# A gated attention layer in two stages: the order table of TensorE's steps laid out anew, with the products with V in pairs

### Which function is being tuned?

```python
# x: (16, 512, 256), ctx_1024: (16, 1601, 256); 16 heads of 16 columns in both attentions
x = x + tanh(g_xattn) * attention(layernorm(x), ctx_1024, ctx_1024, Wq.., Wk.., Wv.., Wo..)
x = x + tanh(g_ffn) * self_attention(layernorm(x), weights mixed from 2 of 8 experts)

def attention(query, key, value, ...):
    q = _proj_heads(query, Wq, bq) * (1.0 / math.sqrt(D))
    k = _proj_heads(key, Wk, bk)
    v = _proj_heads(value, Wv, bv)
    scores = jnp.einsum('bhqd,bhkd->bhqk', q, k)
    attn = jax.nn.softmax(scores, axis=-1)
    out = jnp.einsum('bhqk,bhkd->bhqd', attn, v)
    ...
    return out @ Wo.T + bo

# in the second stage the weights of each batch element depend on that element:
pooled = hidden_states.mean(axis=1)
logits = relu(pooled @ gw1.T + gb1) @ gw2.T + gb2
top_vals, top_idx = jax.lax.top_k(logits, 2)
gates = jax.nn.softmax(top_vals, axis=-1)
```

### Which lines change?

Both strings of `ORDER` are replaced; no function is touched. The table holds the same steps, each kind in the same succession, interleaved differently and with new banks. In the cross stage the 52 `p` stood in 45 places (38 single, 7 pairs) and now stand in 28 (24 pairs, 4 single). In the expert stage the 16 `p` stood in 12 places (8 single, 4 pairs) and now stand in 8 pairs. The `q`, `k`, `v`, `O`, `X`, `a`, `o` and `M` steps move too: in the cross stage they stood next to one another more often before (`M6 o1 k2`, `M5 k2 a1`, `M4 O2 X0`, `o3 v4`) than after (`O3 M2`, the rest between `x` and `s` steps). Removing the words without work on TensorE (`h`, `r`, `t`, `c`), the runs of such steps (one or more of them in succession, ended by an `x`, `s` or `p`) go from 18 to 29 for a batch element of the cross stage, and from 14 to 16 in the expert stage.

```diff
 ORDER = {
     True: """
-        x62 x51 q3 x20 s54 x61 q3 x20 s54 s16 s23 x50 p p x61 x02 h s34 k5 x14 s06 x32 p s01 s46 x53 p x10 s42
-        x63 p x10 s52 s46 p x53 s12 x04 k6 x03 s12 s45 x60 p r s13 s26 s54 x01 p x02 s36 x15 p x20 s46 s31 p x52
...
-        s46 x50 s21 p x46 r s53 s20 s14 x65 p p x02 s36 s15 x40 v3 M6 x24 s51 x30 p p x65 s34 x21 v0 s56 s42 s13
-        x05 p s04
+        s06 x24 p p h x21 s63 x45 q0 s31 x45 s26 q0 x64 s51 s32 s06 x54 p x53 s12 x04 s65 o1 x32 s60 x45 p p x02
+        s63 x14 k5 x61 s03 x45 s62 x01 p p x42 s50 x16 k3 x52 r s14 s60 s53 x12 p p x61 s50 M2 x36 s54 x10 p p
...
+        s64 s02 x35 p p x64 r s03 s12 s56 s04 O3 M2 s61 x50 x34 p p s32 s06 x51 v4 x23 s05 x16 p p x21 s35 s04
+        x62 v3 x51
     """,
     False: """
-        p p x13 x54 s02 w6 w1 h s20 x35 o4 q6 x23 s50 x41 p x25 s63 s40 q1 r s46 x50 s23 p x45 x12 x60 k3 M5 t
-        k4 x12 s03 p x65 s40 p h x31 s24 s50 x63 w2 s16 r s45 s03 x21 p p s64 x53 x20 a1 a6 o5 s31 x46 M2 x30 p
-        p x65 x14 x32 h O0 O5 r s61 s24 s30 o6 v5 M1 x36 x40 v2 X3 x61 x45 X0 w2 H0 s31 l6 s04 s53 p s02 s45 s31
-        p p x20 x54 s13 p h g2 s61 s30 c s52 x46 p x14 s30 s56 s21 r p x04 x35 o6 M2
+        p p x12 s43 s05 x16 w4 h s31 x02 s56 q4 t s25 x13 x06 q4 w1 x03 s52 s46 o1 k5 r x20 x31 s64 k5 M2 x64
+        x03 p p x41 x56 p p s31 x50 x42 a6 a3 r s15 s06 s34 O1 h s62 x53 s40 o1 w6 x35 s42 x10 p p x45 x62 s31
+        O0 M1 x53 x42 x60 p p s41 s23 s65 r v4 s10 x32 x65 v4 h s06 x35 s21 x40 X6 X3 x21 s45 o6 H3 M0 x42 s51
+        l3 p p s40 s26 s15 p p s40 x26 h w1 g5 s03 s24 s56 c x01 r p p s41 x26 x35 o0 M4
     """,
 }
```

More of the change, by code:

```diff
@@ L70 @@
     True: """
-        x62 x51 q3 x20 s54 x61 q3 x20 s54 s16 s23 x50 p p x61 x02 h s34 k5 x14 s06 x32 p s01 s46 x53 p x10 s42
-        x63 p x10 s52 s46 p x53 s12 x04 k6 x03 s12 s45 x60 p r s13 s26 s54 x01 p x02 s36 x15 p x20 s46 s31 p x52
-        s04 x36 p p x15 s23 x40 M6 o1 k2 x40 x53 s61 k2 x45 s06 s13 x24 p x52 s60 s34 s15 x26 p x32 s40 s61 x35
-        p h x43 s20 x65 p x14 s30 x26 p s15 s04 x32 p x63 s51 x04 k2 x30 s45 s16 x23 p x04 s51 r s32 s06 x45 p
-        a1 x23 s40 s65 x21 p s20 x34 x16 M5 k2 a1 s03 s45 x26 p x21 s03 x64 p s15 x23 s60 p x52 x16 s43 k0 o2
@@ L81 @@
-        x05 p s04
+        s06 x24 p p h x21 s63 x45 q0 s31 x45 s26 q0 x64 s51 s32 s06 x54 p x53 s12 x04 s65 o1 x32 s60 x45 p p x02
+        s63 x14 k5 x61 s03 x45 s62 x01 p p x42 s50 x16 k3 x52 r s14 s60 s53 x12 p p x61 s50 M2 x36 s54 x10 p p
+        x32 s61 s45 x30 k6 x40 s51 x23 t a6 s45 s10 s26 x34 p p s52 x06 s31 x45 s02 x63 p p h x50 s26 s43 s15
+        x02 p x64 s03 x12 k5 x61 s04 x23 a5 s60 s14 x25 p p x23 s41 s65 x02 o4 s31 s60 x25 p p x03 s51 s64 s20
+        k5 s13 x60 x24 p p x03 r s12 s46 s05 x31 k2 x40 x65 s31 p p s06 x35 s14 x02 k3 x61 s45 M0 x23 s46 x15 p
@@ new lines @@
+        p s21 x04 s63 s25 s10 x46 p p x12 h s43 s05 x16 p x32 s14 x56 s30 x12 v5 s60 x13 s42 s65 x10 x34 p p x21
+        s56 x34 v0 s26 x54 x13 v0 s21 x65 x43 p p x65 x21 s40 r v3 s21 s50 x46 p p x50 s34 s61 x52 M3 s40 x56
+        x12 p p x61 s35 s02 x46 v3 s02 x16 s54 s03 s21 x65 p p x24 s60 s13 x25 o6 s40 x12 p p x60 h s34 s21 x65
+        p x06 s43 s12 x05 v4 x60 s13 x25 O4 x16 s20 x35 p p x21 s43 s65 x20 X4 o1 s26 s30 s45 x21 p p x23 s05 X1
+        s64 s02 x35 p p x64 r s03 s12 s56 s04 O3 M2 s61 x50 x34 p p s32 s06 x51 v4 x23 s05 x16 p p x21 s35 s04
```

### What does the profiler show before the change?

The page is one execution under the profiler, slowest core; times in us unless marked ns, Lnnn a source line. Parts: engine busy times, 40 slices in busy tenths (PEclk is TensorE's granted clock), DMA queues, the critical chain, the costliest instruction groups (busy, mean ns, idle before and its releaser), DMA issues. The chain is left out here.

```text
span 3951.9 us, 93408 instructions
## 1 busy us (share of the span) xinstructions
PE 3744.8 (95%) x27456; PEld 1414.2 (36%) x27456; DVE 3221.2 (82%) x6141; ACT 2799.4 (71%) x5155; POOL 1036.6 (26%) x1419
## 2 busy tenths in 40 slices
PE   4899999999999999999999999998589999999998
PEld 2233333333333333333333333332234444444443
DVE  5888888888888888888888887886278888888885
ACT  1577777777777777777777776777257777777776
POOL 3213122131221312213121231300234444444441
PEclk7899999999999999999999999999789999999999
DMA  6243343344333343343433434320233333333331
GB/s 182 61 107 101 103 97 86 93 107 109 89 97 90 101 116 90 94 100 98 107 100 95 101 86 108 91 54 12 77 109 116 124 115 124 115 123 116 123 111 56
DMA packets 279026, 393.49 MB, mean 100 GB/s; under 512 B 49794, under 2 KB 200834, under 8 KB 278658
## 3 DMA queue, kind: packets, MB, share of 16 engines
q1 hardware_dynamic: 278658, 388.78, 35.6%
HBM read 217.72 MB, written 170.97 MB: 98 GB/s over the span
## 5 line engine op out<-in xcount | busy, mean ns | idle before, releaser
L895 DVE TENSOR_REDUCE cross_mxp<-cross_bank 128x1 f32<-128x512 f32 (+1 forms) x3328 | 2002.6, 664 | 357.4 <-PE cross_bank L592 343.0
L767 ACT ACTIVATE cross_prob<-cross_bank 128x512 f32<-128x512 f32 (+1 forms) x3328 | 1727.4, 603 | 523.3 <-PE cross_bank L651 504.5
L651 PE MATMUL cross_bank<-cross_qst,cross_kst 64*128 64x512 bf16 (+1 forms) x6656 | 909.9, 379 | 9.5 <-ACT cross_prob L767 6.3
L714 PE MATMUL cross_heads<-cross_prob,cross_vp 128*32 128x512 f32 x6656 | 866.3, 605 | 0.5 <-ACT cross_prob L767 0.3
L895 DVE TENSOR_REDUCE expert_mxp<-expert_bank 128x1 f32<-128x512 f32 x1024 | 635.0, 683 | 87.0 <-PE expert_bank L592 78.7
L592 PE MATMUL cross_bank<-cross_kst,cross_qst 64*128 64x512 bf16 (+1 forms) x4096 | 617.3, 338 | 60.0 <-DVE cross_mxp L895 41.4
L767 ACT ACTIVATE expert_prob<-expert_bank 128x512 f32<-128x512 f32 x1024 | 527.9, 611 | 171.3 <-PE expert_bank L651 168.4
L1065 POOL COPY cross_vp<-cross_vs 128x208 f32<-128x208 f32 x256 | 82.2, 367 | 1633.7 <-DVE cross_vs L913 1035.9
L592 PEld LDWEIGHTS cross_bank<-cross_kst,cross_qst 64*128 64x128 bf16 x4096 | 176.6, 94 | 799.4 <-DVE cross_mxp L895 507.2
L651 PEld LDWEIGHTS cross_bank<-cross_qst,cross_kst 64*128 64x128 bf16 (+1 forms) x6656 | 292.4, 96 | 463.5 <-DVE cross_mxp L895 167.9
L651 PE MATMUL expert_bank<-expert_qst,expert_kst 64*128 64x512 bf16 (+1 forms) x2048 | 283.0, 384 | 12.0 <-DVE expert_mxp L895 5.0
(11 more groups left out here) (166 smaller groups left out, 3160.7 us busy)
## 6 DMA issues: line engine op xcount, KB each, us to landing
cross_k<-cross_parts SPq DMA_DIRECT2D x288, 256.0 KB
cross_kst<-cross_k SPq DMA_DIRECT2D x128, 400.2 KB, 6.5
cross_cT<-in_ctxT SPq DMA_DIRECT2D x16, 1601.0 KB, 8.5
cross_kst<-cross_k SPq DMA_DIRECT2D x128, 200.1 KB, 7.5
cross_q<-cross_parts SPq DMA_DIRECT2D x96, 256.0 KB
expert_q<-expert_parts SPq DMA_DIRECT2D x96, 256.0 KB
expert_k<-expert_parts SPq DMA_DIRECT2D x96, 256.0 KB
cross_qst<-cross_q SPq DMA_DIRECT2D x128, 128.0 KB, 3.7
```

The lines of the kernel that those rows point to most:

```text
L651: mm = pe.matmul(psum[banks[e]][0:KR[kt], :], kst[r, g, hp, half, 128 * kt:128 * kt + KR[kt]], qst[r, g, hp, half, :], start=(half == 0), ...
L714: mm = pe.matmul(heads[32 * j:32 * j + 32, :], vp[g % 2][0:KR[kt], kt, VW * j:VW * j + 32], prob[s % NPROB][0:KR[kt], hp, e, :], start=(kt ...
L767: act.activation(prob[s % NPROB][0:KR[kt], hp, e, :], psum[banks[e]][0:KR[kt], :], ACT.Exp)\
L895: dve.tensor_reduce(out, seen, AX.X, ALU.max).then_inc(ring_free, 1)
```

### What were the times without the change?

| | |
|---|---|
| median of 3 runs | 3950.27 us (3946.81 to 3962.06) |
| profiled execution | 3953.64 us, span 3951.9 us |
| TensorE busy (PE) | 3744.8 us, 95% |
| VectorE busy (DVE) | 3221.2 us, 82% |
| ScalarE busy (ACT) | 2799.4 us, 71% |
| GpSimd busy (POOL) | 1036.6 us, 26% |
| granted TensorE clock, mean | 0.975 |

### What did the forecast say?

TensorE was taken to bound both steady stages. Fewer switches were to save 27 us in the cross stage and 8 in the expert stage, 35 us off, against some 8 us of added stalls: 3923 us, range 3890 to 3957.

### Did it help?

Run time went up by 2.0%.

The new order is slower: 4030.99 us (4028.39 to 4032.27) against 3950.17 us (the table ahead has three of these four runs, with a median of 3950.27), a ratio of 1.0205 with a 95% interval of 1.0187 to 1.0223.

A forecast was written before the change was run, and what follows sets the result against it.

The forecast's parts named there:

- The stages are bound by TensorE: Both steady stages: TensorE busy 162.5 of 164 us in a cross element and 887 of 900 us in the expert stage.
- A PV place that goes is worth 0.23 us: TensorE's PV steps: pairing saves 0.14 us behind and 0.09 in front; 17 cross places save 3.9 us per element.
- a projection or transpose that stands alone costs about 0.2: TensorE's projections and transposes: 11 more separate runs in the cross stage give back 2.2 us per element.
- The same sum for the expert stage: Expert stage: 4 fewer PV places save 0.9 us, 2 more separate runs cost 0.4; net 0.5 us off per element.
- The order adds 0 to 1 us of stalls for an element: TensorE stalls under the new order: 0 to 1 us added per element, likeliest some 8 us in all.
- The strongest way to the other side: Pairs starve the readers, then banks fill: 3 us stall per cross element, 2 per expert; near 3995 us; chance slower 0.13.
- One sign named for that stage: Expert table: a stretch of 27 words without a PV step, named as leaving room to lose through stalls.

### Why was the prediction wrong?

The prediction was 3923 us, 0.7% faster; measured were 4031 us, 2.05% slower. The main cause: in the new order TensorE waits more often for PSUM banks that ScalarE and VectorE have not finished reading. These waits grew from 4.2 to 10.8 us for each of the 16 cross elements (about 105 us in all) and outweighed cheaper steps worth 27 us. Most of the growth ends with ScalarE: of the waits over 0.1 us, those for a bank that ScalarE was reading went from 1.4 to 6.0 us for an element, those for VectorE from 1.6 to 2.0. What shows it are the two orders run with both engines reading half a bank in the cross stage: TensorE's work is unchanged, and the new order went from 81 us slower to 24.5 us faster than the old one (3873.4 against 3897.8 us). With the exponential alone shortened the new order was still 31 us slower (3962.2 against 3931.0 us), as TensorE then waited more for VectorE (3.8 us for an element instead of 2.0).

- *The stages are bound by TensorE, and the order acts through its switches and through stalls.* Right, and it holds after: the granted clock in the cross stage is 1.00, and an element's time is TensorE's steps plus its waits.
- *A PV place that goes is worth 0.23 us, and a projection or transpose that stands alone costs about 0.2, so 1.7 us off for a cross element.* Right in the main. Charged word by word, the steps went from 162.8 to 161.1 us (0.7 to 1.6 us less, where neighbours are grouped otherwise). With only the PV steps of the old table moved into pairs they went down by 3.9 us, as 17 places at 0.23 say. With both readers shortened the new order's steady cross element was 1.5 us shorter (164.4 against 165.9), near this term.
- *The same sum for the expert stage, 0.5 us for an element.* An expert element went from 65.76 to 65.54 us, 0.22 less: the right sign, half the size, 3.5 us in all instead of 8, and only 2 us of it reached the end of the program (80.4 us behind at the border of the stages, 78.4 at the end).
- *The order adds 0 to 1 us of stalls for an element, some 8 us in all.* This is the step that failed. The cross stage got 6.5 us for each element, so the term was 105 us and not 8. Two readings led there. First, the page's busy share of TensorE: 162.5 us of 164 was read as 1.5 us of idle time, but matmul ends in the trace are modelled. A score pair is drawn 0.60 us long and the next step starts 0.44 us after it, so a wait under 0.16 us shows as nothing, and in a line that joins several pairs it shows as a longer bar and not as idle time. Charged word by word the old order waited 4.2 us, and the new one 10.8, of which TensorE's busy share in 1600 us of the cross stage shows 3.6. Second, mean busy shares of 85% and 75% for the two readers were taken as room to spare. They are averages over some 160 us; with seven banks and two for each pair, what counts is the next 3 us. A projection or a pair of PV steps keeps TensorE for 1.9 us, a reader runs dry in it (ScalarE stood idle for 1.66 us behind one product with V's weights), and then gets more tiles than it can empty: at their price TensorE fills three score pairs in 1.3 us, and ScalarE took 3.05 us for their six tiles.
- *The strongest way to the other side: the readers starve and the banks then fill, 3 us of stall for a cross element and 2 for an expert one, near 3995 us.* The right mechanism, given too little weight and half the size for the cross stage; the expert stage did not follow it. One sign named for that stage was misread: the new expert table's longest stretch without a PV step is 29 words and not 27, but the old table already had one of 26.
- Pairing alone isn't the whole story. The old table with only its PV steps moved into pairs took 4143.7 us, 194 us more than before. But the new table with only its pairs parted took 4155.5 us, 124 us more than with them. Moving about twenty PV steps either way, with the bank digits left as they were, costs more than all switches are worth. That each table's bank digits suit the order they stand in is the likely reason; it is argued from these two runs and not tested. In the new order 3.4 us of the small waits of an element stand behind pairs (before 0.1) and 4.8 behind projections and transposes (before 1.3), so both places carry the loss. Which of the moves causes them stays open. Whether other bank digits or other places for the projections would keep the 27 us was not tried.

### What carries over to other kernels?

When an order of steps is changed to save switches of a bound engine, price the switches from start to start, and then follow each buffer: for every step that writes a bank, ask which step filled it last, and whether its reader, counted from when it had work again, is done by then. Mean busy shares did not answer this here, and a bar of a pipelined engine can hide the waits in its modelled length; charge each step its shortest price and sum the rest. To settle whether a loss is waits or work, make the readers cheaper in both versions and compare the two: the bound engine's work stays, waits for the readers go.

### What did the runs show of the hardware?

**Here the price of a switch goes with the tile, not with the type.** The prediction called it a price for standing next to a bf16 step. In before, V's product, then transposes, then a max pair:

```profile
1612.68 1.03 PE L651 MATMUL cross_bank<-cross_qst,cross_kst 64*128 64x512 bf16 x8
1613.63 0.39 PE L592 MATMUL cross_bank<-cross_kst,cross_qst 64*128 64x512 bf16 x2
1613.96 1.13 PE L621 MATMUL cross_bank<-cross_wv,cross_cT 128*128 128x256 f32 x4
1614.93 0.61 PE L660 MATMUL cross_bank<-cross_identb,cross_mparts 128*128 128x128 bf16 x8
1615.47 0.39 PE L592 MATMUL cross_bank<-cross_kst,cross_qst 64*128 64x512 bf16 x2
```

V's f32 product takes 0.97 us ahead of the bf16 transposes, which have its 128*128 tile, and the bf16 transposes take 0.54 us ahead of a bf16 max pair of 64*128; in front of K's f32 product of their own tile they took 0.46. V's product ahead of a max pair took 1.06. And a PV step (128*32) takes 1.00 us ahead of an f32 transpose (128*128) as it does ahead of a bf16 pair. The Trainium skill says as much under "TensorEngine Tiling (Array Packing)", Key Properties: "Changing tiling mode (not just tile) drains the TensorE". The trace agrees, with 0.08 to 0.14 us behind the step and 0.09 in front of the next. Not all of the 0.14 us on K's product is that change: a product with the output weights took 1.93 us ahead of a max pair, 1.83 ahead of the bf16 transposes and 1.78 ahead of f32 transposes, so about 0.05 us belongs to what kind of step follows within the same tile.

**A small VectorE cast takes 2 us beside GpSimd.** Both orders have one wait over 1 us for each element (1.5 and 1.7 us), and in both, VectorE's casts ahead of it end together with an instruction of GpSimd. In after:

```profile
1522.94 0.18 DVE L936 TENSOR_TENSOR cross_mrest<-cross_negm,cross_mparts 128x16 f32<-128x16 f32 x1
1523.02 2.15 POOL L436 TENSOR_TENSOR cross_rest<-cross_kf,cross_parts 128x1024 f32<-128x1024 f32 x1 [0.18 <-POOL cross_parts L433]
1523.16 2.06 DVE L938 CAST cross_mparts<-cross_mrest 128x16 bf16<-128x16 f32 x1
1525.61 2.48 DVE L895 TENSOR_REDUCE cross_mxp<-cross_bank 128x1 f32<-128x512 f32 x4
1526.36 0.39 PE L592 MATMUL cross_bank<-cross_kst,cross_qst 64*128 64x512 bf16 x2 [1.67 <-DVE cross_mxp L895]
```

A cast of 16 columns, 0.21 us elsewhere, lasts until GpSimd's subtraction ends (1525.22 and 1525.17 us), and TensorE then waits 1.67 us for the reduction behind it. The Trainium skill, "SBUF — State Buffer", section Who interferes with whom, has VectorE's casts in its two-port modes and GpSimd share one pair of ports, which is held for a whole instruction; the two ends in this trace agree with that. No run here took GpSimd's work away, so the cause is read and not tested.
